# Reciprocal square roots of a two-layer decoder as powers on GpSimd, in place of logarithm and exponential on ScalarE

### Which function is being tuned?

```python
def _layernorm(x, axis=-1, eps=1e-05):
    m = jnp.mean(x, axis=axis, keepdims=True)
    v = jnp.var(x, axis=axis, keepdims=True)
    return (x - m) / jnp.sqrt(v + eps)

# _L1_attn_ref: H, KV, D = 16, 4, 128; EPS = 1e-06
    def _layernorm(x, w, b):
        mu = jnp.mean(x, axis=-1, keepdims=True)
        xc = x - mu
        var = jnp.mean(xc * xc, axis=-1, keepdims=True)
        return xc * jax.lax.rsqrt(var + EPS) * w + b
    q = _layernorm(q, q_norm_w, q_norm_b)
    k = _layernorm(k, k_norm_w, k_norm_b)
    q = _rope(q, cos, sin)
    k = _rope(k, cos, sin)
    ...
    attn = jax.nn.softmax(scores, axis=-1)
    out = out * jax.nn.sigmoid(gate)
    return out @ w_o.T

# the whole
    x = _layernorm(x + _L0_attn_ref(x, ...))
    x = _layernorm(x + _L0_xattn_ref(x, ctx_512, ctx_512))
    x = _layernorm(x + _L0_ffn_ref(x, ...))      # 32 experts, 6 chosen, and a shared one
    x = _layernorm(x + _L1_attn_ref(x, ...))
    x = _layernorm(x + _L1_xattn_ref(ctx_512, x, ...))   # a learned graph
    x = _layernorm(x + _L1_ffn_ref(x, ...))      # gated, with a Hadamard transform
```

### What was edited?

A column block `root` holds -0.5, and every reciprocal root is GpSimd's `tensor_tensor` with the operation `pow`. For queries and keys a `tensor_scalar` on GpSimd first makes the mean of squares plus epsilon. The logarithms, exponentials and the switches to a table with Ln are gone from ScalarE. In the order of GpSimd's stream the roots stand behind the rotations of their step.

```diff
@@ attention, ScalarE, in project(b, k)
-                    if gated and 1 <= k <= NQ:
-                        a = NQ * b + k - 1
-                        act.wait_ge(ssum_ready, a + 1)
...
-                        act.activation(lnv[:, a % 2, :], ssum[:, a % 2, :], ACT.Ln, bias=eps[:, 0:1], scale=1.0 / HD)\
-                           .then_inc(log_done, 1)
-                        act.wait_ge(log_done, a + 1)
...
-                        act.activation(rstd[:, a % 2, :], lnv[:, a % 2, :], ACT.Exp, scale=-0.5)\
-                           .then_inc(rstd_ready, 1)
@@ attention, ScalarE, around the first gates
-                    if gated and k in (3, 5):
-                        ln_moe.rstd(act, (k - 3) // 2)
                 if gated:
-                    act.preload_act_table_set("exp_and_others")
                     m = HQ // 2
                     first = gateT[:, 0:m, :, :].rearrange("p m s t -> p (m s t)")
                     act.activation(first, first, ACT.Tanh, scale=0.5).then_inc(gate_ready, m)
-                    act.preload_act_table_set("natural_log_exp_and_others")
@@ attention, ScalarE, in the loop over heads
-                    if gates_at(n) and n % HQ == PROJ_HEADS:
-                        act.preload_act_table_set("exp_and_others")
...
-                    if gates_at(n) and n % HQ == HQ - 1:
-                        act.preload_act_table_set("natural_log_exp_and_others")
-                    if normed_at(n, 4):
-                        ln.rstd(act, (n - HQ - 4) // HQ)
-                    if gated and normed_at(n, 6):
-                        ln_graph.rstd(act, (n - HQ - 6) // HQ)
@@ attention, VectorE
-                                dve.wait_ge(log_done, a - 1)
+                                dve.wait_ge(ssum_read, a - 1)
@@ attention, GpSimd, in rope(b, k)
-                        pool.wait_ge(rstd_ready, a + 1)
+                        pool.wait_ge(ssum_ready, a + 1)
+                        v = pown.up(pool.tensor_scalar(lnv[:, a % 2, :], ssum[:, a % 2, :], 1.0 / HD, QK_EPS, ALU.mult, ALU.add))
+                        pool.wait_ge(pown.sem, v)
+                        pool.sem_inc(ssum_read, 1)
+                        v = pown.up(pool.tensor_tensor(rstd[:, a % 2, :], lnv[:, a % 2, :], cm.root[:, :], ALU.pow))
+                        pool.wait_ge(pown.sem, v)
@@ attention, GpSimd, first batch and loop over heads
                 for k in range(NSTEP):
                     rope(0, k)
+                    if gated and k in (3, 5):
+                        ln_moe.rstd(pool, (k - 3) // 2, cm.root)
...
                     for b, k in steps_at(n):
                         rope(b, k)
+                    if normed_at(n, 4):
+                        ln.rstd(pool, (n - HQ - 4) // HQ, cm.root)
+                    if gated and normed_at(n, 6):
+                        ln_graph.rstd(pool, (n - HQ - 6) // HQ, cm.root)
@@ dense stage, ScalarE; GpSimd takes these roots in a block of its own
-                act.preload_act_table_set("natural_log_exp_and_others")
                 high_x(act, xbank, xh, x_turned, xh_ready, 0)
-                ln_attn.rstd(act, 0)
-                ln_graph.rstd(act, 0)
...
-                    if n == SCALE:
-                        for b in range(2):
-                            ln.rstd(act, b)
-                act.preload_act_table_set("natural_log_exp_and_others")
                 un.keep(act, 1)
-                for b in range(2, B):
-                    ln.rstd(act, b)
+            @block.gpsimd
+            def _(pool):
+                ln_attn.rstd(pool, 0, cm.root)
+                ln_graph.rstd(pool, 0, cm.root)
+                for b in range(B):
+                    ln.rstd(pool, b, cm.root)
@@ LayerNorm
-    def rstd(self, act, n):
-        act.wait_ge(self.var_ready, n + 1)
-        act.activation(self.lv[:, n % 2, :], self.ve[:, n % 2, :], ACT.Ln).then_inc(self.log_ready, 1)
-        act.wait_ge(self.log_ready, n + 1)
-        act.activation(self.rs[:, n % 2, :], self.lv[:, n % 2, :], ACT.Exp, scale=-0.5).then_inc(self.rstd_ready, 1)
+    def rstd(self, pool, n, root):
+        pool.wait_ge(self.var_ready, n + 1)
+        pool.tensor_tensor(self.rs[:, n % 2, :], self.ve[:, n % 2, :], root[:, 0:TPB], ALU.pow).then_inc(self.rstd_ready, 1)
```

More of the change, by code:

```diff
@@ L167, in attention_stage @@
             ssum = sb("ssum", [P, 2, 4])
-            eps = sb("eps", [P, 1])
             lnv = sb("lnv", [P, 2, 4])
@@ L200, in attention_stage @@
         squared = sem("squared")
-        log_done = sem("log_done")
-        eps_ready = sem("eps_ready")
-        rstd_ready = sem("rstd_ready")
+        ssum_read = sem("ssum_read")
         ssum_ready = sem("ssum_ready")
@@ L416, in project @@
                             act.activation(square[:, a % 2, :], b_proj[u % 2][:, :], ACT.Square).then_inc(squared, 1)
-                    if gated and 1 <= k <= NQ:
-                        a = NQ * b + k - 1
-                        act.wait_ge(ssum_ready, a + 1)
[L421 to L424, removed]
-                        act.activation(lnv[:, a % 2, :], ssum[:, a % 2, :], ACT.Ln, bias=eps[:, 0:1], scale=1.0 / HD)\
-                           .then_inc(log_done, 1)
-                        act.wait_ge(log_done, a + 1)
-                        if a >= 2:
-                            act.wait_ge(q_ready, a - 1)
-                        act.activation(rstd[:, a % 2, :], lnv[:, a % 2, :], ACT.Exp, scale=-0.5)\
-                           .then_inc(rstd_ready, 1)
                     if QLAG <= k < NQ + QLAG:
@@ L702, in normalise @@
                     m.then_inc(prob_ready, 1)
-                if gated:
-                    pool.memset(eps[:, :], QK_EPS).then_inc(eps_ready, 1)
                 for k in range(NSTEP):
                     rope(0, k)
+                    if gated and k in (3, 5):
+                        ln_moe.rstd(pool, (k - 3) // 2, cm.root)
                     if not gated and k % 2 and k // 2 < len(w.late):
@@ L909, in _ @@
                             act.activation(probT[:, k, h * 512:(h + 1) * 512], src[:, :], ACT.Exp, scale=scale)                               .then_inc(read[turn[kind, u, k, h][0]], 1)
-                    elif kind == "normalise":
-                        ln.rstd(act, u)
             @block.vector
@@ L965, in _ @@
                         pool.wait_ge(stack_zero, b + 1)
+                    if b == B - 1:
+                        ln.rstd(pool, 0, cm.root)
                     pool.wait_ge(hi_ready, b + 1)
@@ L978, in _ @@
                 pad(pool)
+                for b in range(1, B):
+                    ln.rstd(pool, b, cm.root)
 HT = 512
@@ L1163, in pad_shared @@
     pool.wait_ge(own.sem, v)
-    pool.memset(raw[0]["d"][FS - P:P, 1, :], 0.0)
+    v = own.up(pool.memset(raw[0]["d"][FS - P:P, 1, :], 0.0))
+    pool.wait_ge(own.sem, v)
 def moe_load(sp, A, q, raw, loaded):
@@ L1343, in _ @@
                     if n == NU:
-                        act.preload_act_table_set("natural_log_exp_and_others")
+                        act.preload_act_table_set("exp_and_others")
                     if n >= 1:
@@ L1537, in _ @@
                 tables()
+                for b in range(2):
+                    ln.rstd(pool, b, cm.root)
 def early_loads(sp, A, early, gam, loaded):
@@ L1832, in __init__ @@
         self.ve = sb("ln_ve", [P, 2, TPB])
-        self.lv = sb("ln_lv", [P, 2, TPB])
         self.rs = sb("ln_rs", [P, 2, TPB])
         self.var_ready = sem("ln_var_ready")
-        self.log_ready = sem("ln_log_ready")
         self.rstd_ready = sem("ln_rstd_ready")
@@ L1906, in decoder @@
         cm.headmask = sb("headmask", [P, 4])
+        cm.root = sb("root", [P, 4])
         cm.bank = [ctx.enter_context(nc.psum_tensor(f"bank{i}", [P, 512], F32)) for i in range(8)]
@@ L2026, in _ @@
                     pool.memset(ones1[:, :], 1.0).then_inc(ones_ready, 1)
+                    pool.memset(cm.root[:, :], -0.5)
                     pool.memset(kstack[:, :, :], 0.0).then_inc(stack_clear, 1)
```

### What did one profiled run look like?

One profiled execution on the slowest core, in us unless ns is written; L12 is line 12 of the kernel. 1 busy time (PEld: TensorE's weight loads), 2 busy tenths in 40 slices (PEclk: granted clock), 3 DMA queues, 4 the chain that ended last, 5 costly groups with the idle time before them and its releaser, 6 DMA issues. The chain is left out here.

```text
span 1186.7 us, 16695 instructions
## 1 busy us (share of the span) xinstructions
PE 1071.4 (90%) x5324; PEld 833.2 (70%) x5324; DVE 757.5 (64%) x1703; ACT 545.4 (46%) x1396; POOL 444.4 (37%) x534
## 2 busy tenths in 40 slices
PE   8789999999699996999999996869999999988995
PEld 3568888888555543777777774658877877866784
DVE  2687685844477874799999766746267276273534
ACT  3235555566366664322222333455455555454334
POOL 1455343433200101134454323658177187283000
PEclk9999999999799998999999998979999999999997
DMA  7000000000500001611110001000000002000001
GB/s 245 1 1 1 2 1 1 1 1 2 120 1 1 1 1 39 237 41 40 41 41 1 1 1 72 1 0 2 1 1 1 1 2 107 3 1 1 1 1 36
DMA packets 33678, 31.10 MB, mean 26 GB/s; under 512 B 19604, under 2 KB 30805, under 8 KB 32951
## 3 DMA queue, kind: packets, MB, share of 16 engines
q1 hardware_dynamic: 33592, 30.04, 8.1%
HBM read 28.98 MB, written 1.05 MB: 25 GB/s over the span
## 5 line engine op out<-in xcount | busy, mean ns | idle before, releaser
L700 POOL TENSOR_SCALAR L_prob<-L_prob,L_rinv 128x128 f32<-128x128 f32 (+1 forms) x256 | 109.9, 442 | 189.6 <-DVE L_rinv L601 188.7
L460 ACT ACTIVATE L_prob<-bank,L_nmx 128x128 f32<-128x128 f32 (+1 forms) x256 | 104.8, 419 | 23.2 <-DVE L_nmx L597 23.0
L276 PE MATMUL bank<-w_hi,L_xh 128*128 128x512 f32 x192 | 91.7, 478 | 18.4 <-DVE L_xl L524 12.9
L1071 ACT ACTIVATE M_silu<-bank 128x512 f32<-128x512 f32 x52 | 31.1, 598 | 153.8 <-PE bank L1036 153.8
L499 ACT ACTIVATE L_probT<-bank 128x384 f32<-128x384 f32 x128 | 62.4, 488 | 67.8 <-PE bank L338 65.3
L928 DVE TENSOR_REDUCE X_mx<-bank 128x2 f32<-128x512 f32 x128 | 80.3, 683 | 19.5 <-PE bank L858 19.5
L695 POOL TENSOR_TENSOR L_q_rot<-L_t_cos,L_t_sin 128x512 f32<-128x512 f32 x40 | 51.2, 1279 | 97.8 <-DVEq L573 96.5
L338 PE MATMUL bank<-ident,L_prob 128*128 128x128 f32 x384 | 65.3, 279 | 23.3 <-POOL L_prob L700 23.1
L909 ACT ACTIVATE X_probT<-bank 128x512 f32<-128x512 f32 x128 | 68.2, 606 | 37.3 <-PE bank L867 37.1
L1525 POOL TENSOR_TENSOR M_lo_g<-raw_g,M_hi_g 128x768 fp32r<-128x768 f32 x9 | 16.6, 1844 | 177.7 <-DVE M_hi_d L1365 177.7
L276 PE MATMUL bank<-w_lo,L_xh 128*128 128x512 f32 x192 | 79.7, 415 | 0.0
(11 more groups left out here) (309 smaller groups left out, 2967.3 us busy)
## 6 DMA issues: line engine op xcount, KB each, us to landing
wA<-in_L_attn_w_qkv SPq DMA_DIRECT2D x4, 1280.0 KB, 12.9
raw_g<-in_L_ffn_wg SPq DMA_DIRECT2D x16, 192.0 KB, 3.8
raw_u<-in_L_ffn_wu SPq DMA_DIRECT2D x16, 192.0 KB, 4.2
raw_d<-in_L_ffn_wd SPq DMA_DIRECT2D x8, 384.0 KB, 5.1
ffn_raw<-in_L_ffn_W SPq DMA_DIRECT2D x3, 1024.0 KB, 8.8
wA<-in_L_attn_Wq SPq DMA_DIRECT2D x4, 512.0 KB, 7.7
wA<-in_L_attn_Wo SPq DMA_DIRECT2D x1, 2048.0 KB, 14.5
P_wo<-in_L_attn_w_o SPq DMA_DIRECT2D x1, 2048.0 KB, 8.6
```

The costliest lines, as they stand in the source:

```text
L276: m = pe.matmul(b_proj[u % 2][:, :], x[:, kc, i * P:(i + 1) * P], ww, start=(kc == 0 and z == 0), stop=(kc == KC - 1 and z == 2))
L460: m = act.activation(prob[:, n % 3, c0:c1], b_score[n % 2][:, c0:c1], ACT.Exp, bias=nmx[:, n % 4, i:i + 1], scale=-1.0, accum_out=rsum[:, ...
L700: m = pool.tensor_scalar(prob[:, n % 3, c0:c1], prob[:, n % 3, c0:c1], rinv[:, n % 4, i:i + 1], 1.0, ALU.mult, ALU.mult)
```

### What were the times without the change?

| what | value |
|---|---|
| median of 3 runs | 1187.63 us (1185.52 to 1188.15) |
| the profiled execution, its time and its span | 1188.94 us, 1186.7 us |
| TensorE busy | 1071.4 us, 90% |
| VectorE busy | 757.5 us, 64% |
| ScalarE busy | 545.4 us, 46% |
| GpSimd busy | 444.4 us, 37% |
| GpSimd busy, 800 to 820, 880 to 900 and 960 to 980 us | 18.14, 18.97 and 18.97 of 20 us |
| TensorE busy in the same stretches | 18.92, 17.25 and 18.17 of 20 us |
| TensorE waiting for GpSimd's probabilities (L338 for L700), 865 to 910 us | 4.6 us in 2 waits |
| TensorE and ScalarE busy, 770 to 780 us (first tanh of the gates) | 2.98 and 8.73 of 10 us |
| one table load on ScalarE | 1.28 us, 19 in all |

### Faster or slower?

The kernel now needs 4.8% more time.

| | before | after |
|---|---|---|
| median of the runs | 1187.74 us (1185.52 to 1188.15) | 1243.60 us (1243.32 to 1243.84) |
| ratio to before, 95% interval | | 1.0476 (1.0461 to 1.0492) |
| span of the profiled execution | 1186.7 us | 1242.0 us |

A forecast was written before the change was run, and what follows sets the result against it. GpSimd was taken to set the pace in the second attention stage, so work added there is paid in full. The terms, +25 - 10.6, or +14 us less about 1 for slack, gave 1201 us, range 1187 to 1215.

The forecast's parts named there:

- the price of the power: On GpSimd, for query and key groups: no row showed the power, so 0.3 to 0.6 us was assumed, 0.45 in the sum.
- 0.9 us a group: On GpSimd: two small operations and waits, 0.19 + 0.18 + 0.45 + 0.18 less about 0.1 for overlap, per query or key group.
- 27 were to be paid for: Second attention stage: of the 30 groups outside batch 0 some 27 cost their full time, +24 us.
- Batch 0 was to absorb most of its ten groups: Second attention stage: VectorE paces batch 0's ten groups, so most of GpSimd's added work there is absorbed.
- The layer norms in attention: VectorE now also waits for a late GpSimd before it scales a layer norm: +1 us.
- the table loads and the clock near its end: Dense stage: 4.6 us of table loads go, more if the last 12 products avoid half clock: -6 us.
- 2 at its start: Dense stage's start: it loses a table load and the first Silu's wait for two norms, -2 us.
- The two table loads around the first tanh: Attention: two loads of 1.28 us each lie on the path while TensorE idles and go, -2.6 us.
- 24 and 1: Attention: +24 us for the query and key roots on GpSimd, +1 us for VectorE's waits at layer norms.
- 10.6: Gains in us: 6 and 2 in the dense stage, 2.6 from the table loads around the first tanh.

### Why was the prediction wrong?

The direction was right and the size was not: 1201 us was forecast, with a range up to 1215, and 1243.6 us was measured. Below, batch 0 is the attention of layer 1 until the first tanh of the gates, where the first ten groups of queries and keys are rotated, and the 64 heads are the stretch from there to the last head's output, with the other 30 groups.

**The main cause is the power's own time on GpSimd, in a stretch where GpSimd sets the pace.** A power of 128 x 4 took 1.02 us, and with a product of the same shape (223 against 1040 ns in the mean) in its place (which leaves the root out) the kernel took 1211.4 us: 32.2 of the 55.9 us lost are what these 40 powers cost above 40 products. The whole move of the query and key roots, with the layer norms left on ScalarE, took 1236.1 us, 49.6 us above the kernel before.

**The step that failed first** was the price of the power. No row showed one, and the forecast took 0.3 to 0.6 us, or 0.9 us a group with the mean and the waits. It measured 1.50 us a group: the power 1.02 us where 0.45 was in the sum, and all the rest 0.48 where 0.45 was. Of the 30 groups between heads 27 were to be paid for, and as a total that held: the heads lost 39.9 us with these roots alone moved, which is 26.6 times 1.50 us. As a picture of 27 groups paid and 3 free it isn't shown: with a product for the power the 64 heads took 25.5 us less, 0.85 for each of the 30 groups, against the 0.82 between the two operations, and what the cheap pair of operations still adds (0.68 us a group) was paid for in part.

**Batch 0 was to absorb most of its ten groups, and lost 7.8 us.** That follows from the same price. A pair of groups took 8.4 to 8.5 us there before, and GpSimd stood idle for 2.1 of them, waiting for ScalarE's root; its own work and its waits for its own results made the other 6.3. By these numbers 0.9 us a group would make 8.1 us, an estimate that is still under the pair's time; 1.50 us makes it 9.3, and GpSimd becomes the slowest engine. With the query and key roots alone on GpSimd a pair took 9.6 us, and batch 0 7.7 us more. With the cheap product batch 0 was back at 46.5 us (46.4 before).

**The layer norms in attention were priced at 1 us and cost 17.** With them alone on GpSimd, and the query and key roots on ScalarE, the kernel took 1197.2 us, the 64 heads 16.6 us more than before. The forecast saw that VectorE would wait for a late GpSimd, and took the wait for short. But the root stands in GpSimd's order behind one or two rotations, which were back to back before the change too, and the next head's minima stand behind the scaling in VectorE's order. So ScalarE and TensorE stop as well: in the changed kernel one such wait of VectorE was 11.38 us, and TensorE stood 7.93 us behind it. With the root ahead of the rotations of its step 8.6 us came back (1235.0 us). The rest, about 8 us, is not split between the powers of 0.71 us and the handoffs.

**TensorE's clock may have taken a share, which is not separated.** The forecast had no term for it. In the 64 heads TensorE's work took 291.4 us before and 306.5 us after, with nearly the same instructions (1573 and 1580 in the traces), at a mean granted clock of 0.96 and 0.91. It was granted 0.50 (1.2 GHz) for the 4 us behind the wait of 7.93 us, and 1.00 (2.4 GHz) ahead of it. With a product for the power the work took 301.7 us at 0.93. So some of what is put down to the power and to the layer norms may have reached the time through the clock, after TensorE had stood still; how much of the 15.1 us lay on the path, no run shows.

**The dense stage gained 6.9 us where 8 was forecast,** 6 from the table loads and the clock near its end and 2 at its start. The last Silu followed the one before it after 4.2 us, not 8.8, so the 4.6 us of table loads in its way are gone. The 12 products at the end ran at a granted clock of 1.00 (2.4 GHz) where it was 0.50 (1.2 GHz) before, when TensorE had worked only 2.5 of the 6.5 us ahead of them: 3.08 us for 5.50. That is partly luck: with all table loads kept here (query and key roots alone moved) TensorE had worked 2.4 of the 6.5 us ahead, and the same 12 products took 4.50 us, at 0.50 for the first 3 us and near full clock for the rest. Some 0.9 us went back to VectorE, whose scaling of two layer norms now stands ahead of the last product. The start of the stage gave 1.0 us of the 2 that were forecast. On the loads the Trainium skill agrees, on the page "ScalarE: Activation LUTs", section "What ACT_TABLE_LOAD costs", in its 1283 ns for one load, which is the mean in this trace. It adds about 1380 ns of draining to every switch; the rows don't show that here: two loads with an Ln of 0.20 us between them started 1.51 us apart.

**The two table loads around the first tanh** were to give 2.6 us, and gave it. The kernel with the same query and key roots on GpSimd but these loads kept shows both:

```profile
776.80 1.26 POOL L680 TENSOR_TENSOR L_q_rot<-L_q_rot,tab 128x512 f32<-128x512 f32 x1
...
779.88 1.28 ACT L463 ACT_TABLE_LOAD   x1
...
781.18 3.62 ACT L466 ACTIVATE L_gateT<-L_gateT 128x4096 f32<-128x4096 f32 x1
...
784.81 1.28 ACT L467 ACT_TABLE_LOAD   x1
```

From the end of GpSimd's last rotation to the tanh 3.1 us pass there, and 1.7 in the changed kernel (777.4 to 779.1 us); from the tanh to the first output of a head it is 30.2 and 28.9 us. In batch 0 as a whole the first gain doesn't show (54.1 and 54.2 us), as the changed kernel also has two layer norm roots there: each of the two pairs of groups with one took 10.4 us, for 9.6 without. The 1.4 us by which layer 1 starts earlier are not shown to be of the change: with the layer norms alone on GpSimd it started 0.1 us earlier, and in all six traces between 724.9 and 727.1 us.

In all, by the traces: 7.8 us in batch 0 and 55.8 in the 64 heads, less 6.9 in the dense stage and 1.4 ahead of layer 1, make 55.3 us, by which the spans of the two profiled executions differ. Moved alone, the query and key roots cost 47.6 us in batch 0 and the heads (7.7 and 39.9) and the layer norms 16.7 (0.1 and 16.6). The forecast had 24 and 1 for these and, on the other side, 10.6.

### What carries over to other kernels?

Ask which engine takes over the work and whether it is the one that runs back to back in that stretch, and not how little time the work takes where it is. GpSimd was busy for 37% of the span before, but for 91 to 95% of some stretches of 20 us in which the roots went to it. An operation without a row has no price: a wide range is due for it, and its price is multiplied by the number of times it stands on the path (near 40 here). When a small result that another engine waits for moves into a busy in-order stream, look at what stands ahead of it there and at what stands behind the wait on the other side; its place in the order alone was worth 8.6 us.

### What did the runs show of the hardware that was not expected?

A power on GpSimd is far dearer than a product of its shape, and grows with the columns even at this size: 0.70 us for 128 x 2 and 1.02 us for 128 x 4, against 0.20 us (median) for a product of 128 x 4. ScalarE's logarithm and exponential took 0.29 and 0.21 us for the same 128 x 4. The Trainium skill's page "GPSIMD Engine Reference" (section "Engine selection") advises against GpSimd for elementwise work, as about twice as slow as VectorE with two inputs. The traces come near that: 1.27 us for GpSimd's addition of 128 x 512, and 0.68 us for VectorE's product of that shape. For the power the runs show a factor of five to GpSimd's own product.
